# One step of the second layer (token transposes, their evacuation, the low-rank product) issued one iteration earlier

## The chip, the cores and the metric

One Trainium2 chip, one core of it. The time is device microseconds (us) of one execution. A kernel is timed in several runs; the median is given with the lowest and the highest. The profile is of one further execution, whose own time stands beside its span (first to last instruction).

## What is computed

A vision transformer tower of one block, in float32: 16 images of 3 x 96 x 96 become 36 patch tokens of width 192 each, a class token is added (37 tokens per image), then a causal rotary attention layer, then an attention layer whose QKV product has a mixture of eight low-rank experts. Cut to what matters here:

```python
h = tokens(x)                                     # patches, layer norm, linear
h = concat([cls_tok, h])
h = h + attn(layernorm(h))                        # layer one: rope, causal mask
xf = layernorm(h)                                 # layer two from here
probs = softmax(xf @ Wg.T + bg)
top_w, top_idx = top_k(probs, 2)
combine = scatter(top_idx, top_w)                 # 8 experts
hw = (einsum('td,erd->ter', xf, A) + ba) * combine[:, :, None]
qkv = xf @ Wqkv.T + bqkv + 2 * (einsum('ter,eor->to', hw, Bm) + combine @ bb)
h = h + (softmax(q k / 4) v) @ Wproj.T + bproj
```

## The kernel before

The 16 images are cut into six tiles of 2, 3, 3, 3, 3 and 2 images (74 or 111 token rows). A *unit* u is one tile in one layer: units 0 to 5 are layer one, 6 to 11 layer two (`TILES` = 6, `UNITS` = 12). Every engine runs its own program, written out by hand, in order; semaphores tie them together. All have the same loop over u from 0 to 13, and an iteration u works on four units at once: the token and QKV part of unit u, the scores of unit a = u - 1, the softmax transposes and the weighted sum of unit b = u - 2, and the output projection of unit u - 3.

In layer two a unit goes through these steps; the lines are those of the profile of the kernel before:

- VectorE: `stats(u)` and, one root on GpSimd later, `normalise(u)` (L743) write the normalised tokens xn; both run in the iteration ahead, u - 1.
- TensorE: `x_transpose(u)` (L1087, L1091) transposes xn into PSUM bank 4. It waits for xn and for `residual(u-4)`, which reads the same bank.
- ScalarE: `xt_evac(u)` (L474, L475) copies bank 4 to xT in SBUF, in two instructions; a further copy (L573) makes its high part xTh.
- TensorE: `low_rank(u)` (L1127, L1128) multiplies xT with the experts' A and the router's weights, again into bank 4.
- VectorE: `router(u)` (L842 to L861) takes the two best experts and scales the low-rank states (hw, L861); on the way it needs an exponential from ScalarE, `router_exp(u)` (L480), whose sum L854 inverts. `x2_rest` (L870) makes the low part of xT.
- TensorE: `hw_transpose(u)` (L1179, L1180), ScalarE `hw_evac(u)` (L485, L486), VectorE `hw_rest(u)` (L876, L878).
- TensorE: `qk_direct(u)`, then `qkv_experts(u)`: the queries and keys into bank 6 (L1134, L1135, L1139), then the values into bank 7 (the same three lines; the trace calls bank 7 pso).
- ScalarE: `qr_evac(u)` (L493, L494) takes queries and keys, `v_evac(u)` (L506, one instruction per image) the values.
- In the next iteration TensorE runs `qk_transpose` (L1191, L1195), ScalarE `qkt_evac` (L516 writes qT, L519 writes kT), TensorE `scores` (L1223); VectorE `softmax_shift` (L793, L795), ScalarE `exps` (L525); in the iteration after that TensorE `p_transpose` (L1242), ScalarE `pt_evac` (L532), TensorE `attend` (L1251); and in the one after that `o_transpose` (L1268), ScalarE `o_evac` (L542, oT), TensorE `project` (L1302) and VectorE `residual` (L831).

Within an iteration u of layer two TensorE's order is: x_transpose(u), qk_transpose(u-1), low_rank(u), o_transpose(u-3), scores(u-1), p_transpose(u-2), project(u-3), attend(u-2), hw_transpose(u), qk_direct(u), qkv_experts(u). ScalarE's is: xt_evac(u), qkt_evac(u-1), the xTh copy, o_evac(u-3), router_exp(u), pt_evac(u-2), hw_evac(u), exps(u-1), qr_evac(u), v_evac(u). VectorE's is: stats(u+1), router(u), x2_rest(u), normalise(u+1), softmax_shift(u-1), hw_rest(u), residual(u-3), scale_outputs(u-2).

Of the kernel before, what the change touches and what calls it, by code (L numbers as in the profile page):

```python
# [22 lines left out]
DIM = 192  # L23
# [5 lines left out]
TILES = len(COUNT)  # L29
# [43 lines left out]
def vit_tower(nc, x, tokw, tokgb, lnb, cls, lw, con, out):  # L73
    with ExitStack() as ctx:
# [166 lines left out]
        UNITS = 2 * TILES  # L241
# [33 lines left out]
        def rows_of(u):  # L275

            return count(u) * SEQ
# [26 lines left out]
        def x_bank(u):  # L304

            return bank[4]
# [90 lines left out]
        def _(act):  # L397
# [65 lines left out]
            def xt_evac(u):  # L463

                act.wait_ge(tokens_t, u + 1)
                if u >= 1:

                    act.wait_ge(values_ready, u)
                b, n = x_bank(u), rows_of(u)
                if u < TILES:  # L470
                    nc.scalar.activation(xTh[:, :, 0:n], b[:, 0:2 * P].rearrange("p (k t) -> p k t", k=2)[:, :, 0:n],
                                         ACT.Copy).then_inc(tokens_t_out, 1)
                    return
                nc.scalar.activation(xT[0:64, 1, 0:n], b[0:64, P:P + n], ACT.Copy)  # L474
                nc.scalar.activation(xT[:, 0, 0:n], b[:, 0:n], ACT.Copy).then_inc(tokens_t_out, 1)  # L475
# [12 lines left out]
            def qr_evac(u):  # L488

                act.wait_ge(qk_ready, u + 1)  # L490
                act.wait_ge(keys_t, u - 1)
                n = rows_of(u)
                nc.scalar.activation(q_slots(u), bank[6][0:n, 0:DIM].rearrange("p (h d) -> p h d", d=HD), ACT.Copy)  # L493
                nc.scalar.activation(k_slots(u), by_parity(bank[6][0:n, DIM:2 * DIM].rearrange("p (h d) -> p h d", d=HD)),  # L494
                                     ACT.Copy).then_inc(qk_slots2, 1)

            def v_evac(u):
                n = rows_of(u)
                act.wait_ge(key_counters, 1)
                act.wait_ge(d_cn, 16)  # L500
                act.wait_ge(values_ready, u + 1)
                if u >= 3:

                    act.wait_ge(attended, u - 2)
                for i in range(count(u)):
                    e = nc.scalar.activation(vs[0:n, u % 3, :, i, 0:HD],  # L506
                                             bank[7][0:n, 0:DIM].rearrange("p (h d) -> p h d", d=HD), ACT.Copy,
                                             scale=cn[0:n, C_IMG + i:C_IMG + i + 1])
                e.then_inc(values_out, 1)
# [53 lines left out]
            for u in range(UNITS + 2):  # L563
                a, b = u - 1, u - 2
                layer1, layer2 = u < TILES, TILES <= u < UNITS
                if 0 < u < UNITS:
                    xt_evac(u)
                if 0 <= a < UNITS:
                    qkt_evac(a)
                if layer2:  # L570

                    act.wait_ge(tokens_t_out, u + 1)
                    nc.scalar.activation(xTh[:, 0, 0:rows_of(u)], xT[:, 0, 0:rows_of(u)], ACT.Copy).then_inc(tokens_high2, 1)  # L573
                if u >= 3:
                    o_evac(u - 3)
                if layer2:
                    router_exp(u)
                if b == LAST:
                    last_pt_evac()
                elif b >= 0:  # L580
                    pt_evac(b)
                if layer2:
                    hw_evac(u)
                if a == LAST:
                    last_exps()
                elif 0 <= a < LAST:
                    exps(a)
                if layer2:
                    qr_evac(u)
                if u < UNITS:  # L590
                    v_evac(u)
                if u == 1:
                    embed_evac(1)
                if 2 <= u < 5:

                    act.wait_ge(embed_summed, 2)
                    nc.scalar.activation(w2h[:, u - 2], w_qkv2[:, u - 2], ACT.Copy).then_inc(w2_high, 1)
# [324 lines left out]
        def _(pe):  # L922
# [102 lines left out]
            def fill_gap(first, n):  # L1025

                for c, k in later[first:first + n]:
                    mm = windows(c, k, 1, HIGH + W_LOW + X_LOW)
                if first + n == len(later):
                    mm.then_inc(embed_summed, 1)  # L1030
# [91 lines left out]
            def low_rank(u):  # L1122

                pe.wait_ge(tokens_t_out, u + 1)
                w = lws[:, L_AR:L_P2].rearrange("p (k n) -> p k n", k=2)
                n = rows_of(u)
                pe.matmul(bank[4][0:n, 0:P + EXP], xT[:, 0, 0:n], w[:, 0], start=True, stop=False)  # L1127
                pe.matmul(bank[4][0:n, 0:P + EXP], xT[:, 1, 0:n], w[:, 1], start=False,  # L1128
                          stop=True).then_inc(low_rank_ready, 1)
# [21 lines left out]
                high_part(to, xTh[:, 0, 0:n], 0, qk_columns, first=True)  # L1151
                low_part(to, xTl[:, 0:n], 0, qk_columns)

            def qkv_experts(u):

                n = rows_of(u)
                qk, v = bank[6][0:n, 0:2 * DIM], bank[7][0:n, 0:DIM]
                pe.wait_ge(states_high, u - TILES + 1)
                high_part(qk, hwTh[0:KB, 1, 0:n], 1, qk_columns)
                high_part(qk, hwTh[:, 0, 0:n], 2, qk_columns)  # L1160
                pe.wait_ge(states_low, u - TILES + 1)
                low_part(qk, hwTl[0:KB, 1, 0:n], 1, qk_columns)
                low_part(qk, hwTl[:, 0, 0:n], 2, qk_columns, last=True).then_inc(qk_ready, 1)

                pe.wait_ge(scores_shifted, u)
                high_part(v, xTh[:, 0, 0:n], 0, v_columns, first=True)
                low_part(v, xTl[:, 0:n], 0, v_columns)
                high_part(v, hwTh[0:KB, 1, 0:n], 1, v_columns)
                low_part(v, hwTl[0:KB, 1, 0:n], 1, v_columns)
                high_part(v, hwTh[:, 0, 0:n], 2, v_columns)  # L1170
                low_part(v, hwTl[:, 0, 0:n], 2, v_columns, last=True).then_inc(values_ready, 1)
# [85 lines left out]
            def attend(u):  # L1257
                pe.wait_ge(probs_t_out, u + 1)
                pe.wait_ge(values_out, u + 1)
                pe.wait_ge(key_counters, 1)  # L1260
                attend_heads(u, range(6)).then_inc(attended, 1)
# [58 lines left out]
            for u in range(UNITS + 2):  # L1320
                a, b = u - 1, u - 2
                layer1, layer2 = u < TILES, TILES <= u < UNITS
                if 0 < u < UNITS:
                    x_transpose(u)
                if u == 1:
                    fill_gap(10, 1)
                if 0 <= a < UNITS:
                    qk_transpose(a)
                if u == 1:
                    fill_gap(11, 1)  # L1330
                if layer1:
                    if u >= 1 and u + 1 < TILES:
                        embed_token(u + 1)
                    if u >= 3:
                        o_transpose(u - 3)
                    if a >= 0:
                        scores(a)
                    if u >= 3:
                        project(u - 3)
                    if b >= 0:  # L1340
                        p_transpose(b)
                    qk_rotary(u)
                    if u == 1:
                        fill_gap(12, 1)
                    values(u)
                    if u == 0:
                        fill_gap(7, 3)
                    if u == 1:
                        fill_gap(13, 1)
                    if b >= 0:  # L1350
                        attend(b)
                    continue
                if b == LAST:
                    o_transpose(u - 3)
                    project(u - 3)
                    stay_warm(1)
                    last_p_transpose()
                    stay_warm(1)
                    last_attend()
                    stay_warm(11)  # L1360
                    o_transpose(LAST)
                    project(LAST)
                    continue
                if layer2:
                    low_rank(u)
                o_transpose(u - 3)
                scores(a)
                p_transpose(b)
                project(u - 3)
                attend(b)  # L1370
                if a == LAST:
                    stay_warm(14)
                if layer2:
                    hw_transpose(u)
                    qk_direct(u)
                    qkv_experts(u)

# [104 lines left out]
```

## Time and profile before

| | us |
|---|---|
| median of 3 runs | 152.48 (152.3 to 155.07) |
| the profiled execution, own time | 152.38 |
| its span | 150.6 |
| mean granted TensorE clock | 0.993 of full |

The span divides into the embedding of the patches (to about 46 us), layer one, layer two (its first token transposes at 84.4 us) and a tail without token work (from about 135.6 us). A row of a timeline gives the start and the length of an instruction, or of several of one line in a row (x3), in us from the start of the span; the length of a matmul is its own latency, and the next one starts before it ends. A bracket behind a row is the time for which the engine had been idle, and what released it.

### The profile page before, as it was taken

The page shows a single profiled execution, that of the slowest core. Times are in us where ns is not written, and L with a number is a line of the kernel's source. Part 1 is how long each engine was busy: PE and PEld are TensorE (multiplying, and loading weights), DVE is VectorE, ACT ScalarE, POOL GpSimd, SP SyncE. Part 2 cuts the span into 40 slices and gives each one's busy share as a digit, 9 for nine tenths or more (in the row PEclk, how much of TensorE's full clock was granted, in tenths as well). Part 3 has the DMA queues.
Part 4 walks back from the last instruction along what each step waited for, and adds up shares of the span by engine and source line. Part 5 has one row for each costly group of instructions (what it writes and reads, how often), then busy time and mean ns, then how long its engine had stood idle before and what let it go on. Part 6 is the DMA issues. An engine that isn't in the chain of part 4 may idle for free.

```text
span 150.6 us, 4166 instructions
## 1 busy us (share of the span) xinstructions
PE 132.5 (88%) x1626; PEld 108.6 (72%) x1626; DVE 99.4 (66%) x319; ACT 79.1 (53%) x208; POOL 30.1 (20%) x53
## 2 busy tenths in 40 slices
PE   6896999999999889799988898897979799797880
PEld 2376989857999777678777776786767778676770
DVE  2379999931456596979797984764939485583220
ACT  3799997301101243838393746447474745745230
POOL 6005700001311231353434521020111110000000
PEclk9999999999999999999999999999999999999997
DMA  4999950000000000000000000000000000000000
GB/s 141 363 410 416 443 248 0 4 0 0 2 4 2 0 4 0 0 4 0 4 0 0 7 0 4 0 2 4 0 2 4 17 4 22 1 11 16 27 23 15
DMA packets 2933, 8.31 MB, mean 55 GB/s; under 512 B 529, under 2 KB 1122, under 8 KB 2786
## 3 DMA queue, kind: packets, MB, share of 16 engines
q1 hardware_dynamic: 2770, 7.66, 13.2%
q10 hardware_dynamic: 144, 0.39, 1.0%
q8 instruction: 13, 0.21, 0.5%
q14 instruction: 6, 0.05, 0.1%
HBM read 7.59 MB, written 0.45 MB: 53 GB/s over the span
## 4 chain that ended last, share of the span: by engine, by line
PE 60%; ACT 16%; DVE 10%; issue 6%; POOL 3%; DMA 3%; ACTq 0%; POOLq 0%; DVEq 0%
PE pso L975 9%; PE ppt L975 6%; PE ppt L1251 5%; PE ppt L1242 5%; ACT pT L532 4%; ACT xsq L506 4%; PE pso L1223 3%; PE bank L1134 3%; DMA gb<-in_tokgb 3%; PE bank L1042 2%; PE bank L1302 2%; PE bank L1135 2%; PE bank L1139 2%; PE ppt L1268 2%; PE bank L1127 2%
## 5 line engine op out<-in xcount | busy, mean ns | idle before, releaser
L532 ACT ACTIVATE pT<-ppt 111x768 f32<-111x768 f32 (+1 forms) x11 | 8.9, 810 | 13.5 <-PE ppt L1242 13.5
L975 PE MATMUL pso<-xh,ws 128*128 128x240 f32 (+1 forms) x72 | 13.6, 295 | 1.8 <-DVE ws L643 1.2
L506 ACT ACTIVATE xsq<-pso,cn 111x192 f32<-111x192 f32 (+1 forms) x32 | 11.3, 422 | 5.5 <-PE pso L1139 2.6
L975 PE MATMUL ppt<-xh,ws 128*128 128x240 f32 (+1 forms) x72 | 13.4, 293 | 0.0
L975 PEld LDWEIGHTS pso<-xh,ws 128*128 128x128 f32 x72 | 10.4, 189 | 4.0 <-issue 3.8
L1251 PEld LDWEIGHTS ppt<-xsq,pT 111*64 111x64 f32 (+1 forms) x288 | 9.4, 137 | 4.7 <-ACT pT L532 4.0
L1251 PE MATMUL ppt<-xsq,pT 111*64 111x51 f32 (+1 forms) x288 | 10.8, 225 | 1.9 <-ACT pT L532 1.7
L355 POOL TENSOR_TENSOR mv<-mv,cn 111x1 f32<-111x1 f32 (+1 forms) x12 | 6.6, 547 | 26.9 <-DVE mv L731 26.8
L1302 PE MATMUL bank<-lws,oT 96*111 96x192 f32 (+1 forms) x48 | 10.2, 333 | 0.8 <-ACT oT L542 0.8
L975 PEld LDWEIGHTS ppt<-xh,ws 128*128 128x128 f32 x72 | 10.5, 189 | 0.1
L525 ACT ACTIVATE pr<-pr 128x666 f32<-128x666 f32 (+1 forms) x11 | 7.8, 707 | 4.6 <-DVE pr L795 4.6
L842 DVE TENSOR_TENSOR hal<-bank,lws 111x136 f32<-111x136 f32 (+1 forms) x6 | 1.8, 298 | 12.5 <-PE bank L1128 12.5
L1242 PE MATMUL ppt<-cn,pr 128*111 128x128 f32 (+1 forms) x66 | 9.5, 280 | 0.1
L975 PE MATMUL pso<-xl,ws 128*128 128x240 f32 (+1 forms) x48 | 9.4, 287 | 0.0
L975 PE MATMUL ppt<-xl,ws 128*128 128x240 f32 (+1 forms) x48 | 9.3, 285 | 0.0
L793 DVE TENSOR_REDUCE mx<-pso 128x18 f32<-128x666 f32 (+1 forms) x11 | 8.6, 781 | 0.8 <-PE pso L1223 0.8
L795 DVE TENSOR_TENSOR pr<-pso,mx 128x666 f32<-128x666 f32 (+1 forms) x11 | 8.7, 789 | 0.4
L625 DVE SCALAR_TENSOR_TENSOR ws<-win,gb,ws 128x64 fp32r<-128x64 f32 (+1 forms) x24 | 5.9, 311 | 4.2 <-ACT ws L411 4.2
L1242 PEld LDWEIGHTS ppt<-cn,pr 128*111 128x111 f32 (+1 forms) x66 | 7.6, 159 | 1.0 <-issue 0.3
L1302 PEld LDWEIGHTS bank<-lws,oT 96*111 96x111 f32 (+1 forms) x48 | 6.9, 165 | 1.5 <-ACT oT L542 1.1
L1223 PE MATMUL pso<-win 32*37 32x74 f32 x384 | 7.2, 227 | 0.8 <-ACT win L519 0.8
L376 POOL TENSOR_TENSOR hid<-hid,lws 111x192 f32<-111x192 f32 (+1 forms) x6 | 3.5, 588 | 20.6 <-DVE xn L743 20.6
(193 smaller groups left out, 356.5 us busy)
## 6 DMA issues: line engine op xcount, KB each, us to landing
lws<-in_lw SPq DMA_DIRECT2D x1, 2124.0 KB, 14.7
xin<-in_x SPq DMA_DIRECT2D x6, 336.0 KB, 6.3
win<-in_tokw SPq DMA_DIRECT2D x3, 576.0 KB, 7.8
win<-in_tokw SPq DMA_DIRECT2D x2, 384.0 KB, 7.9
win<-in_tokw ACTq DMA_DIRECT2D x1, 384.0 KB, 3.6
cn<-in_con SPq DMA_DIRECT2D x1, 363.5 KB, 8.0
out<-hid SPq DMA_DIRECT2D x4, 83.2 KB
out<-hid SPq DMA_DIRECT2D x2, 55.5 KB
```

The costliest lines, as they stand in the source:

```text
L355: nc.gpsimd.tensor_tensor(mv[0:n, u % 2, 3:4], mv[0:n, u % 2, 2:3], cn[0:n, C_HALF:C_HALF + 1], ALU.pow).then_inc(token_rstd, 1)
L506: e = nc.scalar.activation(vs[0:n, u % 3, :, i, 0:HD], bank[7][0:n, 0:DIM].rearrange("p (h d) -> p h d", d=HD), ACT.Copy, scale=cn[0:n, C_ ...
L525: nc.scalar.activation(p, p, ACT.Exp, scale=SMAX_SCALE).then_inc(exps_ready, 1)
L532: nc.scalar.activation(pT[0:n].rearrange("p (y g) q -> p y g q", y=2), ppt[0:n, :, 0:3 * P].rearrange("p y (g q) -> p y g q", q=SLOT), ACT ...
L625: m = nc.vector.scalar_tensor_tensor(ws[:, c, k, to:to + d.stop - d.start], win[:, c, k, d], gb[:, 10 * c + k, 0:1], ws[:, c, k, d].bitcas ...
L793: m = mark(nc.vector.tensor_reduce(top, s, AX_X, ALU.max))
L795: nc.vector.tensor_tensor(probs(u).rearrange("p (r g) k -> p r g k", r=3), s, top.unsqueeze(3).to_broadcast([P, 3, 2 * c, SEQ]), ALU.subtr ...
L975: mm = pe.matmul(patches(bank[2 * ih + b0], a), weights(c, k, part), moving(v[:, c], a, half, ih), start=opens, stop=closes, skip_group_ch ...
L1223: mm = pe.matmul(to[:, :, i], qT[32 * r:32 * r + 32, u % 2, s, one], kT[32 * r:32 * r + 32, u % 2, s:4:2, one], start=not masked, stop=Tru ...
L1242: mm = pe.transpose(bank[2 + half][0:n, g * P:g * P + P], pr[:, u % 2, at:at + n], ident)
L1251: mm = pe.matmul(bank[2][SLOT * s:SLOT * s + SLOT, g * c * (HD + 1):(g + 1) * c * (HD + 1)], pT[0:n, 2 * g + s, :], vs[0:n, u % 3, 6 * s + ...
L1302: mm = pe.matmul(bank[4][0:n, 0:DIM], oT[0:96, k, 0:n], lws[0:96, at + k * DIM:at + (k + 1) * DIM], start=(k == 0), stop=(k == 1))
```

## The change

For layer two, x_transpose, xt_evac and low_rank of unit u move into iteration u - 1. On TensorE x_transpose(u+1) now stands between the queries and keys of unit u (`qk_experts`) and its values (`values_experts`, both cut out of qkv_experts without other change), and low_rank(u+1) behind the values. On ScalarE xt_evac(u+1) stands between qr_evac(u) and v_evac(u). For unit 6 they go into the iteration of unit 5: x_transpose(6) ahead of attend(3), low_rank(6) behind it, xt_evac(6) behind v_evac(5). The waits follow: xt_evac of units 7 to 11 now waits for the low-rank product and the low part of the unit before (it overwrites xT) and no longer for its values; the xTh copy of unit u now waits for the values of unit u - 1 (they read xTh). VectorE's, GpSimd's and SyncE's programs are unchanged.

```diff
--- before.py
+++ after.py
@@ -463,9 +463,13 @@
             def xt_evac(u):
 
                 act.wait_ge(tokens_t, u + 1)
-                if u >= 1:
+                if 1 <= u < TILES:
 
                     act.wait_ge(values_ready, u)
+                elif u > TILES:
+
+                    act.wait_ge(low_rank_ready, u - TILES)
+                    act.wait_ge(tokens_low2, u - TILES)
                 b, n = x_bank(u), rows_of(u)
                 if u < TILES:
                     nc.scalar.activation(xTh[:, :, 0:n], b[:, 0:2 * P].rearrange("p (k t) -> p k t", k=2)[:, :, 0:n],
@@ -563,13 +567,14 @@
             for u in range(UNITS + 2):
                 a, b = u - 1, u - 2
                 layer1, layer2 = u < TILES, TILES <= u < UNITS
-                if 0 < u < UNITS:
+                if 0 < u < TILES:
                     xt_evac(u)
                 if 0 <= a < UNITS:
                     qkt_evac(a)
                 if layer2:
 
                     act.wait_ge(tokens_t_out, u + 1)
+                    act.wait_ge(values_ready, u)
                     nc.scalar.activation(xTh[:, 0, 0:rows_of(u)], xT[:, 0, 0:rows_of(u)], ACT.Copy).then_inc(tokens_high2, 1)
                 if u >= 3:
                     o_evac(u - 3)
@@ -587,8 +592,12 @@
                     exps(a)
                 if layer2:
                     qr_evac(u)
+                if TILES <= u < UNITS - 1:
+                    xt_evac(u + 1)
                 if u < UNITS:
                     v_evac(u)
+                if u == TILES - 1:
+                    xt_evac(u + 1)
                 if u == 1:
                     embed_evac(1)
                 if 2 <= u < 5:
@@ -1151,10 +1160,10 @@
                 high_part(to, xTh[:, 0, 0:n], 0, qk_columns, first=True)
                 low_part(to, xTl[:, 0:n], 0, qk_columns)
 
-            def qkv_experts(u):
-
-                n = rows_of(u)
-                qk, v = bank[6][0:n, 0:2 * DIM], bank[7][0:n, 0:DIM]
+            def qk_experts(u):
+
+                n = rows_of(u)
+                qk = bank[6][0:n, 0:2 * DIM]
                 pe.wait_ge(states_high, u - TILES + 1)
                 high_part(qk, hwTh[0:KB, 1, 0:n], 1, qk_columns)
                 high_part(qk, hwTh[:, 0, 0:n], 2, qk_columns)
@@ -1162,6 +1171,10 @@
                 low_part(qk, hwTl[0:KB, 1, 0:n], 1, qk_columns)
                 low_part(qk, hwTl[:, 0, 0:n], 2, qk_columns, last=True).then_inc(qk_ready, 1)
 
+            def values_experts(u):
+
+                n = rows_of(u)
+                v = bank[7][0:n, 0:DIM]
                 pe.wait_ge(scores_shifted, u)
                 high_part(v, xTh[:, 0, 0:n], 0, v_columns, first=True)
                 low_part(v, xTl[:, 0:n], 0, v_columns)
@@ -1320,7 +1333,7 @@
             for u in range(UNITS + 2):
                 a, b = u - 1, u - 2
                 layer1, layer2 = u < TILES, TILES <= u < UNITS
-                if 0 < u < UNITS:
+                if 0 < u < TILES:
                     x_transpose(u)
                 if u == 1:
                     fill_gap(10, 1)
@@ -1347,8 +1360,12 @@
                         fill_gap(7, 3)
                     if u == 1:
                         fill_gap(13, 1)
+                    if u + 1 == TILES:
+                        x_transpose(u + 1)
                     if b >= 0:
                         attend(b)
+                    if u + 1 == TILES:
+                        low_rank(u + 1)
                     continue
                 if b == LAST:
                     o_transpose(u - 3)
@@ -1361,8 +1378,6 @@
                     o_transpose(LAST)
                     project(LAST)
                     continue
-                if layer2:
-                    low_rank(u)
                 o_transpose(u - 3)
                 scores(a)
                 p_transpose(b)
@@ -1373,7 +1388,12 @@
                 if layer2:
                     hw_transpose(u)
                     qk_direct(u)
-                    qkv_experts(u)
+                    qk_experts(u)
+                    if u + 1 < UNITS:
+                        x_transpose(u + 1)
+                    values_experts(u)
+                    if u + 1 < UNITS:
+                        low_rank(u + 1)
 
 
 
```

TensorE's order from the last product of queries and keys of unit 8 on. Before, its values (bank 7, called pso) follow at once:

```order
L1139 MATMUL bank6<-xh,hwTl 111x384 x2
L1134 MATMUL pso<-xh,xTh 111x192
L1135 MATMUL pso<-xl,xTh 111x192
L1139 MATMUL pso<-xh,xTl 111x192
L1134 MATMUL pso<-xh,hwTh 111x192
```

In the changed kernel (L1148 is its L1139, L1143 its L1134, L1096 and L1100 are x_transpose) the same place reads:

```order
L1148 MATMUL bank6<-xh,hwTl 111x384 x2
L1096 MATMUL bank4<-cn,xn 128x111
L1100 MATMUL bank4<-cn,xn 64x111
L1143 MATMUL pso<-xh,xTh 111x192
L1144 MATMUL pso<-xl,xTh 111x192
L1148 MATMUL pso<-xh,xTl 111x192
```

The two transposes of unit 9 have moved from behind the values of unit 8 to ahead of them.

TensorE's order from the end of the same values to the scores of unit 8, before (L1191 and L1195 are qk_transpose(8), L1127 and L1128 low_rank(9), L1268 o_transpose(6), L1223 the scores):

```order
L1139 MATMUL pso<-xh,hwTl 111x192
L1087 MATMUL bank4<-cn,xn 128x111
L1091 MATMUL bank4<-cn,xn 64x111
L1191 MATMUL bank5<-cn,qr 96x111 x2
L1195 MATMUL bank6<-cn,qr 96x111 x4
L1127 MATMUL bank4<-lws,xT 111x136
L1128 MATMUL bank4<-lws,xT 111x136
L1268 MATMUL ppt<-cn,rows_out 96x37 x4
L1223 MATMUL pso<-win 37x2x37 x18
```

The same place in the changed kernel (L1136 and L1137 are low_rank(9), L1204 and L1208 qk_transpose(8)):

```order
L1148 MATMUL pso<-xh,hwTl 111x192
L1136 MATMUL bank4<-lws,xT 111x136
L1137 MATMUL bank4<-lws,xT 111x136
L1204 MATMUL bank5<-cn,qr 96x111 x2
L1208 MATMUL bank6<-cn,qr 96x111 x4
L1281 MATMUL ppt<-cn,rows_out 96x37 x4
L1236 MATMUL pso<-win 37x2x37 x18
```

low_rank(9) has changed places with qk_transpose(8).

ScalarE's order from qr_evac(8) to the xTh copy of unit 9, before (L506 is v_evac, L474 and L475 xt_evac, L516 and L519 qkt_evac):

```order
L493 ACTIVATE qr<-bank 111x192
L494 ACTIVATE qr<-bank 111x2x6x16
L506 ACTIVATE xsq<-pso,cn 111x12x16 x3
L474 ACTIVATE xT<-bank 64x111
L475 ACTIVATE xT<-bank 128x111
L516 ACTIVATE win<-bank 96x2x111
L519 ACTIVATE win<-bank 96x4x111
```

And in the changed kernel (L478 and L479 are xt_evac, L510 is v_evac):

```order
L497 ACTIVATE qr<-bank 111x192
L498 ACTIVATE qr<-bank 111x2x6x16
L478 ACTIVATE xT<-bank 64x111
L479 ACTIVATE xT<-bank 128x111
L510 ACTIVATE xsq<-pso,cn 111x12x16 x3
L520 ACTIVATE win<-bank 96x2x111
L523 ACTIVATE win<-bank 96x4x111
```

xt_evac has moved from behind v_evac to ahead of it.

## Rows read from the trace of the kernel before

**Rows 1.** Page, part 1: busy time, share of the span, instructions.

```profile
PE 132.5 (88%) x1626; PEld 108.6 (72%) x1626; DVE 99.4 (66%) x319; ACT 79.1 (53%) x208; POOL 30.1 (20%) x53
```

**Rows 2.** Page, part 4: the chain that ended last, by engine.

```profile
PE 60%; ACT 16%; DVE 10%; issue 6%; POOL 3%; DMA 3%; ACTq 0%; POOLq 0%; DVEq 0%
```

**Rows 3.** Waits: engine, line, waited for; total us, times, longest us.

```profile
DVE hal L842 <- PE bank L1128: 12.5, 5, 3.0
...
PE bank L1127 <- ACT xT L475: 3.8, 5, 0.8
```

**Rows 4.** Timeline of ScalarE, from v_evac(8) to v_evac(9).

```profile
109.93 1.05 ACT L506 ACTIVATE xsq<-pso,cn 111x192 f32<-111x192 f32 x3 [0.46 <-PE pso L1139]
110.86 0.25 ACT L474 ACTIVATE xT<-bank 64x111 f32<-64x111 f32 x1
...
111.14 0.35 ACT L516 ACTIVATE win<-bank 96x222 f32<-96x222 f32 x1
111.38 0.54 ACT L519 ACTIVATE win<-bank 96x444 f32<-96x444 f32 x1
...
112.86 0.21 ACT L480 ACTIVATE rt<-rt 111x8 f32<-111x8 f32 x1 [0.29 <-DVE rt L846]
...
117.67 0.33 ACT L493 ACTIVATE qr<-bank 111x192 f32<-111x192 f32 x1 [0.40 <-PE bank L1139]
117.90 0.32 ACT L494 ACTIVATE qr<-bank 111x192 f32<-111x192 f32 x1
118.68 1.05 ACT L506 ACTIVATE xsq<-pso,cn 111x192 f32<-111x192 f32 x3 [0.46 <-PE pso L1139]
```

**Rows 5.** Timeline of TensorE, the same iteration and the next scores.

```profile
111.31 0.48 PE L1127 MATMUL bank<-lws,xT 128*111 128x136 f32 x2 [0.78 <-ACT xT L475]
...
111.95 0.29 PE L1268 MATMUL ppt<-cn,rows_out 37*96 37x37 f32 x4
112.17 0.67 PE L1223 MATMUL pso<-win 32*37 32x74 f32 x36
...
115.41 0.32 PE L1179 MATMUL bank<-cn,hw 111*128 111x111 f32 x1
...
117.48 0.25 PE L1134 MATMUL pso<-xh,xTh 128*111 128x192 f32 x1
...
118.34 0.26 PE L1087 MATMUL bank<-cn,xn 111*128 111x111 f32 x1
...
118.54 0.35 PE L1191 MATMUL bank<-cn,qr 111*96 111x111 f32 x2
118.73 0.54 PE L1195 MATMUL bank<-cn,qr 111*96 111x111 f32 x4
...
120.97 0.67 PE L1223 MATMUL pso<-win 32*37 32x74 f32 x36
```

**Rows 6.** Timeline of VectorE, the same iteration.

```profile
113.48 0.16 DVE L854 RECIPROCAL rt<-rt 111x1 f32<-111x1 f32 x1
...
114.07 0.29 DVE L861 TENSOR_TENSOR hw<-hal,xn 111x128 f32<-111x128 f32 x1
...
116.76 0.34 DVE L831 TENSOR_TENSOR hid<-hid,bank 74x192 f32<-74x192 f32 x1
```

**Rows 7.** Timeline behind the last unit, all engines: kT to scores.

```profile
136.73 0.41 ACT L519 ACTIVATE win<-bank 96x296 f32<-96x296 f32 x1
...
137.25 0.48 PE L1223 MATMUL pso<-win 32*37 32x74 f32 x24 [0.79 <-ACT win L519]
```

**Rows 8.** Timeline at the first unit of layer two, all engines.

```profile
84.80 0.23 ACT L474 ACTIVATE xT<-bank 64x74 f32<-64x74 f32 x1 [0.25 <-PE bank L1091]
...
85.21 0.33 PE L1191 MATMUL bank<-cn,qr 74*96 74x74 f32 x2 [0.45 <-POOL qr L368]
...
85.84 0.41 ACT L519 ACTIVATE win<-bank 96x296 f32<-96x296 f32 x1
...
86.77 0.45 PE L1223 MATMUL pso<-win 32*37 32x74 f32 x19
```

## The prediction

> **What bounds the kernel now.** I read the page first, then the waits, then the timelines of one iteration, engine by engine. TensorE is busy 88% of the span [rows 1] and has 60% of the chain that ended last, ScalarE 16%, VectorE 10% [rows 2]: the second layer is a round trip between TensorE and ScalarE with VectorE beside it. The waits name the place of the change: VectorE waits 12.5 us in five pieces for the low-rank product (L1128), TensorE 3.8 us in five pieces for the evacuated tokens xT (L475) [rows 3]. The second of these is on the path, the first need not be: the state hw is made at 114.07 + 0.29 = 114.36 [rows 6], its transpose (L1179) starts at 115.41 [rows 5], behind attend, so VectorE is about 1.05 us early although it waited.
>
> I measure from V, the start of v_evac in one iteration: 109.93 [rows 4]. ScalarE issues its three instructions in 0.93 us (to 110.86), the two of xt_evac in 0.28 (to 111.14), qT 0.24 later kT, which ends at 111.38 + 0.54 = 111.92 [rows 4]. TensorE starts low_rank at 111.31, o_transpose at 111.95 and scores at 112.17 [rows 5]. So scores come 2.24 us behind V, and 2.29 us in the next iteration (118.68 [rows 4] to 120.97 [rows 5]). What ends last there is not kT but low_rank (0.64 us) and o_transpose (0.22 us), held up by xT.
>
> **Part by part: low_rank and xt_evac leave the path.** In the changed order ScalarE runs xt_evac between qr_evac and v_evac. qr_evac starts at 117.67 and 117.90, and v_evac only at 118.68 [rows 4]: with the spacing of 0.23, xt_evac starts at 118.13 and has issued by 118.41. It fits in a gap in which ScalarE waits for the values, so I price it at nothing; without that gap it would cost its 0.28 us. Then v_evac is followed directly by qkt_evac. The scores now wait for kT: 0.93 + 0.24 + 0.54 = 1.71 us, and 0.11 us from the end of kT to the first score. That last step can be read where no token work stands in between, in the iteration behind the last unit: kT ends at 136.73 + 0.41 = 137.14, scores start at 137.25 [rows 7]. So scores come 1.82 us behind V: 2.24 to 2.29 less 1.82 saves 0.42 to 0.47.
>
> **What is queued behind the moved product.** low_rank(u+1) stands ahead of qk_transpose(u) on TensorE and waits for xT. From the start of xt_evac to low_rank is 110.86 to 111.31, 0.45 us [rows 4, 5], so it can start at 118.13 + 0.45 = 118.58; TensorE has issued the values by 118.34 [rows 5], or 118.54 with the transposes ahead of them. It therefore waits 0.04 us, runs 0.64, and qk_transpose starts at 119.22 instead of 118.54. Queries end 0.35 later (119.57), keys 0.19 + 0.54 later (119.95) [rows 5], and with 0.11 for the wake-up ScalarE could have them at 119.68 and 120.06. It asks for them at V' + 0.93 = 119.81 and V' + 1.17 = 120.05, where V' = 118.88 (below). The cover just holds: v_evac hides the 0.68 us that qk_transpose is late. Any later start of low_rank is paid in full.
>
> **What the moved transposes cost.** Before, x_transpose stood behind the values, in time in which TensorE went on to wait. Now it stands between qk_experts and values_experts, and v_evac waits for the values. No row shows it there. Nearest is its own place: 118.34 to 118.54, 0.20 us for the pair from start to start [rows 5]. From below it costs nothing, if the weight loads of the values were hiding it; a gain I exclude, because the pair must be issued before the values. From above it costs twice the 0.26 us that one lasts [rows 5], 0.52, if each ran to its end. I take 0.20, the row of the same instructions in a full stream. So V' is 118.68 + 0.20 = 118.88, and an iteration saves 0.22 to 0.27, say 0.25. There are five such iterations (units 7 to 11): 1.25 us.
>
> The Trainium skill, "TensorE: Matmul & The Clock Gate", section "Part 4: PE-mode transpose", gives some 275 ns for one transpose in a kernel's context. By that figure, taken as a cost in the stream, the pair is an estimated 0.55 us and the iteration would lose about 0.1 instead of gaining. The 0.26 us of the row agrees with it as a latency; the 0.10 us between the starts in the same rows speaks against it as a cost.
>
> **The first unit of layer two.** For unit 6 the transposes and the product go into the iteration of unit 5. ScalarE's xt_evac waited 0.25 us for them at 84.80, so it can start near 84.55; 0.45 later low_rank starts at about 85.0 and holds TensorE 0.64 us at most, to 85.64. But qk_transpose(5), which GpSimd releases at 85.21, is then up to 0.43 late [rows 8]. Before, kT ended at 85.84 + 0.41 = 86.25 and scores came at 86.77 [rows 8], with low_rank and o_transpose in front. Now: 86.25 + 0.11 + 0 to 0.43 = 86.36 to 86.79. I count 0.1 us gained (bounds 0.4 gained, nothing).
>
> **Costs at nothing.** The two waits added to xt_evac (the older low-rank product, the older low part) are met most of an iteration before. The wait for the values added ahead of the xTh copy is met, since v_evac of the same unit has passed it. residual(u-3), for which x_transpose(u+1) waits, ends at 116.76 + 0.34 = 117.10 [rows 6]; x_transpose takes the place at which the values start now, 117.48 [rows 5]: 0.38 us to spare. No DMA is moved, and SP's and GpSimd's programs are as before. VectorE's router starts some 1.5 us earlier with low_rank (118.58 against 120.06, below); then it waits at L854 for the exponential (L480), which stands on ScalarE behind qT, kT, xTh and oT. That is no loss as long as VectorE stays ahead of TensorE.
>
> **Sum.** 1.25 + 0.1 = 1.35 us off the profiled execution's 152.38 us (span 150.6 and 1.8 around it), which is 0.1 below the median of 152.48: 151.0 us. With the transposes free it is 5 x 0.45 + 0.4 = 2.65 off, 149.7; with 0.52 for the pair it is 5 x (0.45 - 0.52) = 0.35 lost, 152.7. Two per cent, 3.05 us, is about what can be told from no change here, so the likeliest result counts as none.
>
> **Rivals.** *The move gives it all back.* A transpose pair in front of the values at 0.52 us, or low_rank 0.25 us late in front of qk_transpose, cancels the saving: 152.3 to 152.7. For it: the 0.26 us per transpose, and a cover for qk_transpose that is used up to 0.01 us. Against it: the 0.10 us from start to start, and ScalarE's idle gap before v_evac. *VectorE's wait is the bound.* If the iteration hung on the router, the product at 118.58 instead of V + 1.38 = 120.06 would be 1.48 us earlier, five times: 7.4 us, 145.0. For it: 12.5 us is the largest wait of VectorE [rows 3]. Against it: hw lies ready for 1.05 us. *VectorE holds up the values* (the slower side). x_transpose waits for residual(u-3), which stands on VectorE behind router, softmax_shift and hw_rest; now the values, v_evac, low_rank and qk_transpose stand behind x_transpose. VectorE's spare is 0.38 us plus what the early router brings. The exponential ran at V + 2.93 (112.86 [rows 4]), of which 0.29 was a wait for VectorE; without that and without xt_evac's 0.28 it comes at V' + 2.36. The reciprocal L854 followed 0.62 us behind it (113.48 [rows 6]); at V' + 2.98 it is 0.57 earlier against V than before (V + 3.55), 0.37 after the 0.20 by which V' is late. The spare is then about 0.75 us; a new delay of VectorE cancels the saving at 0.75 + 0.27 = 1.0 us per iteration, and decides for slower from 1.0 + 3.05/5 = 1.6. At 1.7 us it costs 0.95 five times, less the 1.35: 3.4 us more, 155.8. For it: the wait for the exponential now falls on VectorE. Against it: no row shows more than 0.29 us lost between the two engines at that place.
>
> **How the numbers follow.** The forecast, 151.0 with its own range 149.9 to 152.0, has 0.73; everything given back 0.14; the router as the bound, in whole or in a part that passes 2%, 0.08; VectorE holding up the values 0.05. Faster by over 2% is the third case: 0.08. Slower is the fourth: 0.05. The rest, 0.87, is within 2%. The range takes in both bounds of the transposes and leaves out the far cases: 149.6 to 152.7.
>
> **What would show it.** In the profile of the changed kernel: xt_evac on ScalarE ending before v_evac starts; v_evac to scores 1.8 us instead of 2.24; scores waiting for kT (L523 there) and TensorE's wait for xT nearly gone; 0.2 us more from the last qk_experts product to v_evac; an iteration of 8.5 us instead of 8.76 (109.93 to 118.68 [rows 4]); VectorE's wait moved from the product to the exponential. It is wrong if kT waits for the keys' transposes, if the values start more than 0.3 us later behind qk_experts, or if hw_transpose turns out to wait for VectorE.

## The result, and the profile after

The changed kernel takes 150.66 us (median of four runs, 150.59 to 150.71). The ratio to the kernel before, timed on the same chip, is 0.9883 with a 95% interval of 0.9867 to 0.9899: 1.2% faster, which by the 2% of the forecast is no change. Two of the four runs of the kernel before (median 153.77, lowest 152.3) were disturbed, and the ratio leaves them out. The forecast was 151.0 in a range of 149.6 to 152.7. The profiled execution took 150.61 us with a span of 148.8, against 152.38 and 150.6.

The page hardly tells: TensorE's share stays at 88% [rows 1], and its share of the chain that ended last goes from 60 to 58%, ScalarE's from 16 to 18% [rows 2]. From the page of the changed kernel, its busy times and the chain by engine:

```profile
PE 131.3 (88%) x1626; PEld 108.6 (73%) x1626; DVE 99.7 (67%) x319; ACT 77.5 (52%) x208; POOL 29.9 (20%) x53
...
PE 58%; ACT 18%; DVE 9%; issue 7%; DMA 3%; POOL 2%; ACTq 0%; DVEq 0%; POOLq 0%
```

The waits do, of the changed kernel (engine, line, waited for; total us, times, longest):

```profile
DVE hal L851 <- PE bank L1137: 5.7, 5, 1.5
...
PE pso L1236 <- ACT win L523: 3.4, 6, 0.8
```

VectorE's wait for the low-rank product is down from 12.5 to 5.7 us [rows 3]. TensorE's 3.8 us for xT [rows 3] are no longer among the large waits; in their place TensorE waits 3.4 us for kT (L523), as the forecast had it. A wait that fell by 6.8 us went with a gain of 1.8 us: the larger part of it was not on the path.

The same iteration on ScalarE after the change, to be read against [rows 4]:

```profile
108.07 0.33 ACT L497 ACTIVATE qr<-bank 111x192 f32<-111x192 f32 x1 [0.75 <-PE bank L1148]
...
108.51 0.25 ACT L478 ACTIVATE xT<-bank 64x111 f32<-64x111 f32 x1
108.65 0.26 ACT L479 ACTIVATE xT<-bank 128x111 f32<-128x111 f32 x1
109.27 1.05 ACT L510 ACTIVATE xsq<-pso,cn 111x192 f32<-111x192 f32 x3 [0.37 <-PE pso L1148]
110.20 0.35 ACT L520 ACTIVATE win<-bank 96x222 f32<-96x222 f32 x1
110.43 0.54 ACT L523 ACTIVATE win<-bank 96x444 f32<-96x444 f32 x1
...
117.74 1.05 ACT L510 ACTIVATE xsq<-pso,cn 111x192 f32<-111x192 f32 x3 [0.36 <-PE pso L1148]
```

xt_evac (L478, L479) now runs in the gap ahead of v_evac (L510), and ScalarE still idles 0.37 us behind it. kT starts at V + 1.16 instead of V + 1.45, and the next V comes 8.47 us later, where it was 8.75. TensorE in the same stretch, to be read against [rows 5]:

```profile
106.72 0.43 PE L1143 MATMUL bank<-xh,hwTh 73*111 73x384 f32 x1
...
107.87 0.26 PE L1096 MATMUL bank<-cn,xn 111*128 111x111 f32 x1
107.97 0.26 PE L1100 MATMUL bank<-cn,xn 111*64 111x111 f32 x1
108.00 0.32 PE L1143 MATMUL pso<-xh,xTh 128*111 128x192 f32 x1
...
108.84 0.26 PE L1148 MATMUL pso<-xh,hwTl 128*111 128x192 f32 x1
108.96 0.48 PE L1136 MATMUL bank<-lws,xT 128*111 128x136 f32 x2
109.51 0.36 PE L1204 MATMUL bank<-cn,qr 111*96 111x111 f32 x2
...
111.07 0.63 PE L1236 MATMUL pso<-win 32*37 32x74 f32 x36 [0.60 <-ACT win L523]
```

The pair (107.87, 107.97) stands in front of the values (108.00). low_rank starts right behind the values, 0.05 us after xT ended at 108.65 + 0.26, and scores come at V + 1.80, waiting for kT. VectorE in the same iteration:

```profile
109.72 0.30 DVE L851 TENSOR_TENSOR hal<-bank,lws 111x136 f32<-111x136 f32 x1 [1.10 <-PE bank L1137]
...
110.25 0.23 DVE L855 TENSOR_SCALAR rt<-hal,rt 111x8 f32<-111x8 f32 x1
...
111.56 0.16 DVE L863 RECIPROCAL rt<-rt 111x1 f32<-111x1 f32 x1 [0.33 <-ACT rt L484]
...
115.17 0.27 DVE L885 TENSOR_TENSOR hwTl<-bank,hwTh 73x111 fp32r<-73x111 f32 x1 [0.68 <-ACT hwTh L490]
```

It waits 0.33 us for the exponential, as foreseen, and 0.68 for ScalarE's copy of hw before hw_rest. It runs ahead of TensorE, not behind it.

An iteration can be cut into three parts: from the first score to the first `qk_experts` product by hwTh (L1143 at 106.72 above), from there to V, from V to the next scores. Read from both timelines, for units 6 to 10 whose scores begin and end the parts:

| | before, us | after, us | gained, sum |
|---|---|---|---|
| scores to the product by hwTh | 3.84, 4.07, 4.07, 4.15, 4.15 | 3.84, 3.92, 4.04, 4.12, 4.12 | 0.24 |
| that product to V | 2.25, 2.35, 2.36, 2.36, 2.36 | 2.43, 2.55, 2.55, 2.55, 2.52 | -0.92 |
| V to the next scores | 1.98, 2.24, 2.24, 2.29, 2.19 | 1.42, 1.80, 1.80, 1.80, 1.80 | 2.32 |

With 0.05 us ahead of the first scores (86.77 to 86.72) and 0.03 in the last iteration that makes 1.72: the scores behind the last unit go from 137.25 [rows 7] to 135.53. The rest of the 1.77 lies behind them.

### The profile page after: what moved, and what is told of

Its sections match the earlier page's. It is cut to its first block, busy times and chain, and to the rows that moved or that the text cites. A ratio compares the mean times of both kernels' runs of the same rounds, so it can differ in the third digit from the quotient of the medians.

```text
span 148.8 us, 4171 instructions
## 1 busy us (share of the span) xinstructions
PE 131.3 (88%) x1626; PEld 108.6 (73%) x1626; DVE 99.7 (67%) x319; ACT 77.5 (52%) x208; POOL 29.9 (20%) x53
## 4 chain that ended last, share of the span: by engine, by line
PE 58%; ACT 18%; DVE 9%; issue 7%; DMA 3%; POOL 2%; ACTq 0%; DVEq 0%; POOLq 0%
PE pso L984 9%; PE ppt L984 6%; ACT pT L536 5%; PE ppt L1255 5%; PE ppt L1264 5%; ACT xsq L510 4%; PE pso L1236 4%; PE bank L1143 3%; DMA gb<-in_tokgb 3%; PE bank L1051 2%; PE bank L1315 2%; PE bank L1148 2%; PE bank L1144 2%; ACT win L523 2%; PE bank L1083 1%
## 5 line engine op out<-in xcount | busy, mean ns | idle before, releaser
L510 ACT ACTIVATE xsq<-pso,cn 111x192 f32<-111x192 f32 (+1 forms) x32 | 11.3, 422 | 5.0 <-PE pso L1110 2.6
L1236 PEld LDWEIGHTS pso<-win 32*37 32x37 f32 x384 | 5.2, 107 | 4.9 <-ACT win L520 3.6
L984 PEld LDWEIGHTS pso<-xl,ws 128*128 128x128 f32 x48 | 7.2, 189 | 0.3 <-issue 0.3
```

The costliest lines, as they stand in the source:

```text
L510: e = nc.scalar.activation(vs[0:n, u % 3, :, i, 0:HD], bank[7][0:n, 0:DIM].rearrange("p (h d) -> p h d", d=HD), ACT.Copy, scale=cn[0:n, C_ ...
L984: mm = pe.matmul(patches(bank[2 * ih + b0], a), weights(c, k, part), moving(v[:, c], a, half, ih), start=opens, stop=closes, skip_group_ch ...
L1236: mm = pe.matmul(to[:, :, i], qT[32 * r:32 * r + 32, u % 2, s, one], kT[32 * r:32 * r + 32, u % 2, s:4:2, one], start=not masked, stop=Tru ...
```

## The experiments

Two theories stood against each other. P: what counts is that xt_evac went from behind v_evac to ahead of it, so that kT and the scores come sooner, less the pair in front of the values. R: what counts is that VectorE's router starts sooner. All kernels below are the changed one with the edit shown.

**The product back in its place.** Only low_rank goes back into the next iteration, behind qk_transpose (the lines that are added); the pair and xt_evac stay.

```diff
-                    if u + 1 == TILES:
-                        low_rank(u + 1)
...
+                if layer2:
+                    low_rank(u)
...
-                    if u + 1 < UNITS:
-                        low_rank(u + 1)
```

> The changed kernel with one move undone: low_rank(u+1) goes back behind qk_transpose(u) in the next iteration; the transposes and xt_evac stay where the change put them. Theory P (what was saved lies on the round trip between TensorE and ScalarE: the scores no longer wait for xT, the product and the output transposes): scores still come 1.8 us behind V, because TensorE has 0.6 us to spare before them, so about 150.7 us (150.4 to 151.0). Rival R (the saving comes from VectorE's router, which starts earlier): the product comes some 0.55 us later in five iterations, about 153.4 us.

Measured: 150.83 us (150.79 to 151.05), ratio 0.9891 (0.9872 to 0.991). From V to scores 1.80 to 1.81 us in four units, as in the changed kernel. VectorE's wait for the product in this kernel, and the same iteration on ScalarE, TensorE and VectorE:

```profile
DVE hal L851 <- PE bank L1137: 7.9, 5, 2.1
...
109.68 1.05 ACT L510 ACTIVATE xsq<-pso,cn 111x192 f32<-111x192 f32 x3 [0.37 <-PE pso L1148]
...
111.49 0.63 PE L1236 MATMUL pso<-win 32*37 32x74 f32 x36 [0.72 <-ACT win L523]
...
115.58 0.27 DVE L885 TENSOR_TENSOR hwTl<-bank,hwTh 73x111 fp32r<-73x111 f32 x1 [0.58 <-ACT hwTh L490]
```

The wait for the product grew from 5.7 to 7.9 us and the time hardly moved; VectorE still idles 0.58 us ahead of hw_rest, where it idled 0.68 in the changed kernel. R falls, and moving low_rank was worth nothing by itself.

**The evacuation back in its place.** Only xt_evac(u+1) goes back behind v_evac(u); low_rank keeps its new place.

```diff
-                if TILES <= u < UNITS - 1:
-                    xt_evac(u + 1)
                 if u < UNITS:
                     v_evac(u)
-                if u == TILES - 1:
+                if TILES - 1 <= u < UNITS - 1:
                     xt_evac(u + 1)
```

> The changed kernel with the other move undone: ScalarE's xt_evac(u+1) goes back behind v_evac(u); TensorE's order stays. P: low_rank now starts 0.93 + 0.45 = 1.38 us behind V with qk_transpose queued behind it, so qk_transpose starts at V + 1.93, keys are there at V + 2.78, kT ends at V + 3.32 and scores come at V + 3.4 instead of 1.8: +1.6 us in five iterations, 8 us, about 158.7 us (slower than the kernel before). R: the product is as late as it was before, so the time of before, about 152.4 us.

Measured: 165.51 us (161.79 to 173.68), above both. The mechanism is the one that P names. ScalarE and TensorE of this kernel, one iteration at full clock:

```profile
101.99 1.05 ACT L510 ACTIVATE xsq<-pso,cn 111x192 f32<-111x192 f32 x3 [0.65 <-PE pso L1146]
...
103.36 0.48 PE L1134 MATMUL bank<-lws,xT 128*111 128x136 f32 x2 [1.55 <-ACT xT L479]
103.92 0.36 PE L1202 MATMUL bank<-cn,qr 111*96 111x111 f32 x2
...
104.69 0.54 ACT L523 ACTIVATE win<-bank 96x444 f32<-96x444 f32 x1
...
105.33 0.64 PE L1234 MATMUL pso<-win 32*37 32x74 f32 x36 [0.46 <-issue]
```

low_rank waits 1.55 us for xT at the head of TensorE's queue, qk_transpose (L1202) waits behind it, and kT comes at V + 2.70 instead of 1.16. The scores start at 105.33, 3.34 us behind V instead of 1.80. Over the five iterations they come 1.30, 1.54, 1.54, 1.53 and 1.45 us later behind V than in the changed kernel, in sum 7.4 us of the 14.9 by which this kernel is above it; the rest shows in the windows of this kernel (us, PE busy, PEld, DVE, ACT, POOL, then the granted clock, DMA share, GB/s):

```profile
104.00:112.00 8.00, 7.05 (x103) 5.75 (x101) 6.02 (x24) 3.93 (x13) 1.13 (x2) 1.00 0.01 3
112.00:117.00 5.00, 3.29 (x54) 2.84 (x55) 2.57 (x15) 2.68 (x11) 0.00 (x0) 0.76 0.02 3
117.00:122.00 5.00, 5.00 (x38) 4.15 (x38) 2.07 (x6) 1.67 (x4) 0.59 (x1) 0.50 0.00 0
```

The granted clock fell to 0.50, which is 1.2 of 2.4 GHz. From scores to scores, the iteration that begins at 115.26 takes 13.77 us and the last one 11.49; in the next kernel, at full clock, the same two take 10.01 and 7.54, together 7.7 us less. To see whether the clock is all of the excess, this next kernel keeps the order and fills the wait: 20 matmuls whose results nothing reads stand between the values and low_rank.

```diff
+                        pe.wait_ge(qk_slots2, u - TILES + 1)
+                        stay_warm(20)
                         low_rank(u + 1)
```

> evac_behind_values came out some 3 us and more above the 158.7 us of the queue alone, with a granted TensorE clock that falls to half in stretches of layer two. Here TensorE runs 20 filler matmuls (their results are used by nothing) in the 1.6 us in which low_rank waits for xT, so that it is not idle there. If the excess is the clock: the granted clock stays at full level and the time is that of the queue, 158.7 us (158 to 159.5). If the excess is something else: 162 us or more, as before.

Measured: 158.25 us (158.12 to 159.13), ratio 1.0394 (1.0345 to 1.0443). The clock of this kernel stays up, here the window in which it had fallen:

```profile
112.00:122.00 10.00, 9.05 (x129) 7.72 (x128) 6.15 (x24) 5.18 (x17) 1.00 (x3) 1.00 0.02 5
```

The scores come 2.72 to 3.34 us behind V, as without the filler. So the order costs 7.6 us against the changed kernel (the 8.0 of P's figure, nearly), and the clock the rest.

These 7.6 us are not what xt_evac's place is worth by itself, since here low_rank stands ahead of qk_transpose and hands its wait on. Its worth follows from taking the moves together: without low_rank's move the gain stays (above), and the pair only costs (next). Of the three moves xt_evac's is the one that gains. A kernel with both xt_evac and low_rank back in their places was not run.

**The pair twice.** The transposes of units 7 to 11 are issued twice, into the same place.

```diff
+                if u > TILES:
+                    pe.transpose(b[:, 0:n], xn[0:n, u % 2, 0:P], unit)
+                    pe.transpose(b[0:64, P:P + n], xn[0:n, u % 2, P:DIM], unit)
```

> The changed kernel with the two token transposes of units 7 to 11 issued twice in a row (the first pair is overwritten by the second). P with the pair at 0.20 us in the stream: +0.20 in five iterations, about 151.7 us. If a transpose costs its full length (0.52 us for the pair): about 153.3 us. If the pair is hidden: 150.7 us.

Measured: 151.39 us (151.2 to 154.98), ratio 0.9942 (0.9924 to 0.9959). The difference of the two ratios, 0.0059 of 152.4, is 0.9 us or 0.18 for each pair. TensorE of this kernel:

```profile
108.01 0.26 PE L1097 MATMUL bank<-cn,xn 111*128 111x111 f32 x1
108.11 0.26 PE L1098 MATMUL bank<-cn,xn 111*64 111x111 f32 x1
108.20 0.26 PE L1099 MATMUL bank<-cn,xn 111*128 111x111 f32 x1
108.30 0.26 PE L1103 MATMUL bank<-cn,xn 111*64 111x111 f32 x1
```

Four transposes start 0.09 to 0.10 us apart though each lasts 0.26. From the product by hwTh to V it takes 2.74 us instead of 2.55. The pair costs 0.18 to 0.20 us in the stream.

**The pair in a gap.** TensorE idles between qk_direct and qk_experts, where it waits for hw. There the pair should be hidden. x_transpose waits for residual(u-3), so that is put ahead of hw_rest on VectorE.

```diff
+                    residual(u - 3)
                     hw_rest(u)
...
-                    qk_experts(u)
                     if u + 1 < UNITS:
                         x_transpose(u + 1)
+                    qk_experts(u)
                     values_experts(u)
```

> The changed kernel with x_transpose(u+1) between qk_direct(u) and qk_experts(u), where TensorE waits 0.13 us for the high part of hw, and VectorE's residual(u-3) ahead of hw_rest(u), where VectorE idles 0.5 to 0.8 us. P: the pair costs 0.07 instead of 0.20 us on the path in five iterations: about 150.0 us (149.7 to 150.3), V 2.4 us behind the first qk_experts product instead of 2.55. R (VectorE has no spare time): hw_rest comes 0.3 us later, about 152.2 us.

Measured: 150.14 us (149.95 to 153.13), ratio 0.9847 (0.9829 to 0.9865). All of it in this kernel's timelines of TensorE and ScalarE:

```profile
106.46 0.26 PE L1098 MATMUL bank<-cn,xn 111*128 111x111 f32 x1
106.56 0.26 PE L1102 MATMUL bank<-cn,xn 111*64 111x111 f32 x1
106.59 0.43 PE L1145 MATMUL bank<-xh,hwTh 73*111 73x384 f32 x1
...
108.82 0.27 PEld L1138 LDWEIGHTS bank<-lws,xT 128*111 128x111 f32 x2 [0.23 <-ACT xT L479]
108.94 1.05 ACT L510 ACTIVATE xsq<-pso,cn 111x192 f32<-111x192 f32 x3 [0.17 <-PE pso L1150]
110.15 0.54 ACT L523 ACTIVATE win<-bank 96x444 f32<-96x444 f32 x1
110.78 0.63 PE L1238 MATMUL pso<-win 32*37 32x74 f32 x36 [0.45 <-ACT win L523]
```

The pair is hidden: from the product by hwTh to V it is 2.35 us, the figure of before. The gain is 0.5 us, where five pairs at 0.20 make 1.0, because V to scores went to 1.84, and in the iteration of unit 6 from 1.42 to 1.60: V now comes so soon that low_rank's weight load waits 0.23 us for xT, the keys behind it come late, and kT starts at V + 1.21. The cover of qk_transpose that the forecast had found used up to 0.01 us is gone here. So P's 150.0 was met by two misses that cancel: the pair is hidden whole, five times 0.19 instead of 0.13, and the scores come later behind V, which P did not have. VectorE still idles 0.22 to 0.60 us ahead of hw_rest, so R falls.

**The masked copies of the values off ScalarE.** What stands between V and kT is v_evac, one instruction per image. In layer two ScalarE here copies the values once (to vrow), and GpSimd makes the masked copies, which attend asks for only two iterations later. The first piece of the edit is GpSimd's, the second stands in v_evac, the third in attend.

```diff
+            def spread(u):
+
+                n = rows_of(u)
+                pool.wait_ge(values_out, u + 1)
+                pool.wait_ge(attended, u - 2)
+                for i in range(count(u)):
+                    e = nc.gpsimd.tensor_tensor(
...
+                e.then_inc(values_spread, 1)
...
+                if u >= TILES:
...
+                    nc.scalar.activation(vrow[0:n, u % 2], bank[7][0:n, 0:DIM], ACT.Copy).then_inc(values_out, 1)
+                    return
...
+                    pe.wait_ge(values_spread, u - TILES + 1)
```

> The changed kernel, and in layer two ScalarE takes the values of a unit out of PSUM with one copy instead of one masked copy per image; GpSimd makes the masked copies in SBUF, due only two iterations later. P: v_evac gets 0.7 us shorter, but qk_transpose still stands behind low_rank: keys are there at V + 1.04, kT ends at V + 1.58, scores come at V + 1.7 instead of 1.8, and 0.4 us sooner behind the last unit, where no product is in the way: about 0.8 us less, 149.8 us. If v_evac alone set the time of the scores: 0.7 in four units and 0.4 in two, 147.1 us.

Measured: 149.54 us (149.45 to 152.65), ratio 0.9807 (0.9788 to 0.9826), near P's figure. ScalarE in layer two of this kernel, where the granted clock was 1.00:

```profile
112.16 0.33 ACT L524 ACTIVATE vrow<-pso 111x192 f32<-111x192 f32 x1 [0.36 <-PE pso L1168]
...
112.79 0.35 ACT L540 ACTIVATE win<-bank 96x222 f32<-96x222 f32 x1 [0.30 <-PE bank L1224]
```

With low_rank in front of qk_transpose (L1224), ScalarE now waits 0.30 us for its queries; kT starts at V + 1.01 and the scores come at V + 1.65. So the next kernel joins it with the first experiment, low_rank behind qk_transpose.

> The same with low_rank(u+1) behind qk_transpose(u), as in late_product. P: nothing stands between the values and qk_transpose, so qT goes at V + 0.23, kT ends at V + 1.0, scores come at V + 1.1 instead of 1.8; 0.7 us in four units, 0.4 in two: 3.5 us less than 150.8, about 147.3 us (146.8 to 148.0). If VectorE's router, which gets its product later against the scores, is by then the bound: 148.5 us or more, with hw_rest waiting behind softmax_shift.

Measured: 147.05 us (146.91 to 147.13), ratio 0.9643 (0.9624 to 0.9662). That is 3.6% faster than the kernel before, and 3.6 us faster than the changed one; low_rank's place, worth nothing in the first experiment, is worth 2.5 us here. Its timelines of ScalarE, TensorE and VectorE:

```profile
107.86 0.36 PE L1224 MATMUL bank<-cn,qr 111*96 111x111 f32 x2
108.20 0.33 ACT L524 ACTIVATE vrow<-pso 111x192 f32<-111x192 f32 x1 [0.36 <-PE pso L1168]
...
108.66 0.54 ACT L543 ACTIVATE win<-bank 96x444 f32<-96x444 f32 x1
109.30 0.63 PE L1256 MATMUL pso<-win 32*37 32x74 f32 x36
...
112.87 0.85 DVE L824 TENSOR_TENSOR pr<-pso,mx 128x666 f32<-128x666 f32 x1
113.64 0.26 DVE L905 TENSOR_TENSOR hwTl<-bank,hwTh 73x111 fp32r<-73x111 f32 x1
```

kT starts at V + 0.46, scores at V + 1.10; an iteration takes 7.7 to 7.8 us instead of 8.3 to 8.5. VectorE no longer idles before hw_rest (113.64 follows softmax_shift directly), so it now stands level with TensorE. The last kernel adds the pair in the gap, with residual ahead of hw_rest.

> The same with the pair in the gap, as in pair_in_gap: x_transpose(u+1) behind qk_direct(u), residual(u-3) ahead of hw_rest(u) on VectorE. The two gains add up only while VectorE is ahead: 146.8 us. P expects that it no longer is: softmax_shift ends at about V + 5.3, the residual at V + 5.65, and the transposes could go at V + 5.05, so TensorE waits for the residual about 0.6 us in front of qk_experts in four or five iterations: about 149.5 us, slower than spread_late.

Measured: 150.73 us (149.12 to 152.06), ratio 0.9839 (0.9757 to 0.9922), and P's 149.5 lies among its four runs. VectorE holds TensorE up here, in its timeline and its waits:

```profile
PE bank L1118 <- DVE hid L860: 2.1, 3, 0.7
...
106.39 0.29 PE L1118 MATMUL bank<-cn,xn 111*128 111x111 f32 x1 [0.73 <-DVE hid L860]
```

x_transpose waits 0.73, 0.68 and 0.68 us for residual in three iterations, with the experts and the values behind it. What hid the pair in one kernel costs time in the next, where VectorE's spare is gone. The medians lie 3.7 us apart, but not all of that is the wait: from 106.40 to 110.00 the granted clock is 0.55. The profiled executions (150.58 against 147.09) differ by 3.5 us; each of the three waits makes its iteration some 0.65 us longer, 2.0 in all, and the iteration at low clock takes 9.94 us where the two behind it take 8.42 and 8.38, another 1.5. P had such waits in four or five iterations, where there were three, and no fall of the clock.

## Why the prediction was right

*V to scores 2.24 to 2.29 us down to 1.82.* Measured 1.80. The end of kT sets it, and putting xt_evac back, with low_rank still ahead of qk_transpose, takes it to 3.34.

*xt_evac costs nothing in ScalarE's gap.* It runs at 108.51, and 0.37 us of the gap are left.

*The pair costs 0.20 us, not nothing and not 0.52.* Measured 0.16 to 0.20 in five iterations, and 0.18 when doubled. A transpose's 0.26 us is its latency. The Trainium skill's figure for it ("TensorE: Matmul & The Clock Gate", "Part 4: PE-mode transpose"), taken as a cost in the stream, would have made it an estimated 0.55; the measured 0.16 to 0.20 decides against that reading.

*low_rank ahead of qk_transpose is just covered.* It is, with more room than forecast: it takes 0.55 us in the stream (108.96 to 109.51) where 0.64 was counted, and kT follows qT by 0.23 us. A low_rank that is late, the forecast's first rival, appears in the kernel with the pair in the gap: there it waits 0.23 us.

*VectorE's 12.5 us are not the bound.* Measured by the product put back: nothing gained by its early start. The rival of 145.0 falls. VectorE holding up the values does not happen in this change (it idles 0.68 us ahead of hw_rest) but does in the last experiment. The forecast's working for it was too careful: the reciprocal (L863) ran at V + 2.29, where it had V' + 2.98.

*What was mis-sized.* 1.77 us were gained where the sum gave 1.35. Two terms are off. The iteration from unit 6 to unit 7 saved 0.56 behind V instead of 0.45, since the scores of unit 6, a tile of 74 rows, now wait for its kT, which is shorter than that of the others (0.41 us instead of 0.54), and before waited for a low_rank of full size. And 0.27 us came from a part that the sum did not have, from scores to the product by hwTh. More than half of it, 0.15, lies in one iteration; there the transposes of the softmax come 0.47 us behind the first score instead of 0.62. In the program they wait for o_evac, which reads the bank that they overwrite, and in the trace they start 0.15 us behind its end before and after; o_evac ends at 95.31 before, 0.47 behind the first score, and at 94.73 after, 0.32 behind it. With low_rank's wait for xT gone from in front of it, o_transpose runs while the scores still wait for kT. This is read from the rows and was not tried by itself. That the gain came out above the sum is luck as far as these 0.27 us go: the forecast had no term there. Against that, unit 6 began only 0.05 us sooner instead of 0.1, and the pair took 0.92 in all instead of 1.0.

## What to carry to other kernels

The largest wait of an engine can be worth nothing: ask for how long its result then lies ready before it is used. In queues run in order, a short instruction is worth moving if it stands between the two ends of a round trip and a gap that exists already can take it; a product that must wait at the head of a queue charges its wait to all that stands behind it. Work that is due only iterations later (here the masked copies) is the first to take off the engine in the round trip, and each step taken has to be checked again for which engine is level next.

## What was not expected of the hardware

*The clock.* In the kernel with the evacuation back in its place TensorE waited for xT once in each of five iterations: 1.24, 1.55, 1.55, 1.55 and 1.49 us. After the third and the fifth of these waits the granted clock was about 0.50 for some 9.6 us, from 114.8 to 124.4 and from 138.2 to 148.0; after the first two it stayed at 1.00. In four runs of that kernel the time spread from 161.79 to 173.68; with the same order and the waits filled with idle matmuls (down to 0.25 us) it was 158.12 to 159.13, and the clock stayed at 1.00 through layer two. Adding matmuls that compute nothing gained at least 2.7 us, from the lowest run without them to the highest with them. In the last kernel a wait of 0.73 us stood right before the fall to 0.55, and two of 0.68 were followed by none; whether that wait caused it was not tried.

*VectorE beside GpSimd.* One small VectorE instruction of the router became longer once GpSimd made the masked copies: 0.23 us in the changed kernel (L855 at 110.25 above), a median of 0.40 in the kernel with the copies on GpSimd and low_rank late. Its timelines of GpSimd and VectorE:

```profile
108.61 1.44 POOL L392 TENSOR_TENSOR xsq<-vrow,cn 111x192 f32<-111x192 f32 x3 [0.21 <-ACT vrow L524]
109.64 0.43 DVE L875 TENSOR_SCALAR rt<-hal,rt 111x8 f32<-111x8 f32 x1
...
110.10 0.21 ACT L499 ACTIVATE rt<-rt 111x8 f32<-111x8 f32 x1 [0.48 <-DVE rt L875]
```

It ends at 110.07, with GpSimd's last copy (110.05), and ScalarE's exponential waits for it. In the kernel of the first experiment, which has the same order of TensorE and no such copies, all six of these instructions take 0.23 us. Here four start while GpSimd's last copy runs; they take 0.37 to 0.43 and end 0.02 to 0.03 us behind it. The other two meet no copy, or its last 0.03 us, and take 0.23. So it is the copies that hold the instruction up. The Trainium skill, "SBUF — State Buffer", section "Who interferes with whom", says that VectorE and GpSimd share one pair of ports as an exclusive lock, and that a tensor_scalar may want the pair. The two ends fit that; that the ports are the reason is read off, and no run here shows it.
